# Attention and adapter over eight batches: feature-major input and output, a reordered pipeline and a paired key layout

## The diff under test

- The host hands x over feature major and takes the output back feature major, so the transposes of x and of the residual on TensorE go; the residual is added by VectorE at the end (`finish`), from x1 in SBUF and the up projection in PSUM.
- The output projection of a batch stands behind the scores of the next, and the key projection is split around attention.
- The key bias is written into PSUM by ScalarE ahead of the projection, which accumulates onto it.
- Keys and values are kept in pairs of heads (or of value elements): the innermost two are adjacent, the next pair 64 elements on.
- Values reach their blocks by four DMAs per batch; all key blocks are copied by ScalarE, both query halves are masked by GpSimd.
- Placing the probabilities and the output weights move from VectorE to ScalarE; demodulation of the output is applied in the residual.
- x and the rows have four buffers; the loop over batches is unrolled.

The core of the diff; removed lines are left out, as they stand in the kernel above.

```diff
+        xT = [sb(f"xT{i}", KC, N) for i in range(AHEAD)]
+        xb = [sb(f"xb{i}", KC, N) for i in range(2)]
+        row_bc = [sb(f"row_bc{i}", ROWS) for i in range(AHEAD)]
+        w_k = [sb(f"w_k{i}", KC, F) for i in range(2)]
         w_o = [sb(f"w_o{i}", KC, F) for i in range(2)]
+        w_down = [sb(f"w_down{i}", KC, HID) for i in range(3)]
+        w_up = [sb(f"w_up{i}", F) for i in range(3)]
+        out_sb = [sb(f"out_sb{i}", NT, KC, TOK) for i in range(2)]
+        keyT = sb("keyT", NB, HP, NR, PAIRS)
         key_q = sb("key_q", NB, NR, NU, H)
+        key_k = sb("key_k", NB, NA, HP, NR, PAIRS)
+        val = sb("val", NU, HP, NR, PAIRS)
+        val_k = sb("val_k", NA, NU, HP, NR, PAIRS)
         row_max = sb("row_max", NB, NQ * NA)
         probs = sb("probs", NQ, NA, NB, H)
...
+            def load_x(e):
+                if e >= AHEAD:
+                    sp.wait_ge(proj_mm, after(e - AHEAD, 2, 2))
+                    sp.wait_ge(xb_ready, after(e - AHEAD, 1, 1))
+                sp.dma_start(xT[e % AHEAD][:, :, :], x[e]).then_inc(x_in[e % AHEAD], 16)
...
+            def place_values(e):
+                sp.wait_ge(val_ready, after(e, 2, 2))
+                if e >= 1:
+                    sp.wait_ge(att_mm, after(e - 1, 2, 2))
+                else:
+                    sp.wait_ge(vals_zero, 1)
+                for a in range(NA):
+                    part = slice(a * 32, (a + 1) * 32)
+                    sp.dma_start(val_k[part, a].rearrange("p u x r l -> p (u x r l)"),
+                                 val[part].rearrange("p u x r l -> p (u x r l)")).then_inc(val_k_placed, 16)
+            def store_out(e):
+                for t in range(NT):
+                    sp.wait_ge(out_ready, after(e, 2, t + 1))
+                    sp.dma_start(out[e][:, t], out_sb[e % 2][:, t]).then_inc(out_free[e % 2], 16)
...
+            for e in range(B + 1):
+                if e + 3 < B:
+                    load_rows(e + 3)
+                    load_x(e + 3)
+                if e + 1 < B:
+                    place_values(e + 1)
+                if e >= 1:
+                    store_out(e - 1)
...
+            def set_written_bits():
+                for b in range(NB):
+                    for t in range(4):
+                        last = nc.tensor.matmul(ps_proj[:, b, t * P:(t + 1) * P], ident[:, :], ident[:, :],
+                                                is_transpose=True, start=(t == 0), stop=(t == 3), skip_group_check=True)
+                last.then_inc(bits_set, 1)
...
+            def project(e, b):
+                pe.wait_ge(x_in[e % AHEAD], dma_done(e, AHEAD))
+                pe.wait_ge(wk_ready, after(e, 1, 1))
+                pe.wait_ge(bias_ready, after(e, 1, 1))
+                for u in range(NU):
+                    t = b * NU + u
+                    for k in range(KC):
+                        last = nc.tensor.matmul(ps_proj[:, b, u * F:(u + 1) * F], xT[e % AHEAD][:, k, t * P:(t + 1) * P],
+                                                w_k[e % 2][:, k, :], start=False, stop=(k == KC - 1), skip_group_check=True)
+                last.then_inc(proj_mm, 1)
...
+                    pe.wait_ge(key_q_ready, after(e, 2, b + 1))
+                    pe.wait_ge(key_k_ready, after(e, 2, b + 1))
+                    if e >= 1:
+                        pe.wait_ge(probsT_ready, after(e - 1, 2, b + 1))
                     for q in range(NQ):
                         for c in range(NC_):
                             r = c * NQ + q
                             last = nc.tensor.matmul(
                                 ps_scores[c * SLOTS:(c + 1) * SLOTS, b, q].rearrange("p a j -> p (a j)"),
                                 key_q[:, b, r].rearrange("p u h -> p (u h)"),
+                                key_k[:, b, :, :, r].rearrange("p a x l -> p (a x) l"), start=True, stop=True)
                     last.then_inc(scores_mm, 1)
...
+            def attend(e):
+                pe.wait_ge(val_k_placed, 16 * NA * (e + 1))
+                if e >= 1:
+                    pe.wait_ge(x1_ready, after(e - 1, 2, 2))
                 for half in range(2):
+                    pe.wait_ge(probsT_ready, after(e, 2, half + 1))
                     for u in range(NU):
                         for q in range(half * QH, (half + 1) * QH):
                             for c in range(NC_):
                                 last = nc.tensor.matmul(
                                     ps_att[c * SLOTS:(c + 1) * SLOTS, u, q * KEYS:(q + 1) * KEYS],
                                     probsT[:, q, c, u].rearrange("p b h -> p (b h)"),
+                                    val_k[:, :, u, :, c * NQ + q], start=True, stop=True)
                         if half == 1:
...
+            def adapter_up(e):
+                pe.wait_ge(hid_ready, after(e, 1, 1))
+                if e >= 1:
+                    pe.wait_ge(out_ready, after(e - 1, 2, 2))
+                for m in range(KC):
+                    for t in range(NT):
+                        part = slice(t * HID, (t + 1) * HID)
+                        last = nc.tensor.matmul(ps_adapter[:, t, m * TOK:(m + 1) * TOK], w_up[e % 3][part, m * P:(m + 1) * P],
+                                                hid[part, :], start=True, stop=True)
+                        if m == KC - 1:
+                            last.then_inc(up_mm, 1)
...
+            for e in range(B + 1):
+                if e < B:
+                    scores(e)
+                if e >= 1:
+                    output_projection(e - 1)
+                if e < B:
+                    transpose_probs(e)
+                if e + 1 < B:
+                    project(e + 1, 0)
+                if e < B:
+                    attend(e)
+                if e + 1 < B:
+                    project(e + 1, 1)
+                if e >= 1:
+                    adapter_down(e - 1)
+                if e < B:
+                    transpose_att(e)
+                if e >= 1:
+                    adapter_up(e - 1)
...
+            def seed_bias(e):
+                if e >= 1:
+                    act.wait_ge(val_ready, after(e - 1, 2, 2))
+                    act.wait_ge(keyT_ready, after(e - 1, 2, 2))
                 else:
+                    act.wait_ge(k_bias_in, 16)
+                    act.wait_ge(bits_set, 1)
+                nc.scalar.activation(ps_proj[:, :, :].rearrange("p b (u f) -> p (b u) f", u=NU),
+                                     k_bias[:, :].unsqueeze(1).to_broadcast([P, TILES, F]), ACT.Copy).then_inc(bias_ready, 1)
...
+            def place_probs(e, half):
+                act.wait_ge(probsT_mm, after(e, 2, half + 1))
+                if e >= 1:
+                    act.wait_ge(att_mm, after(e - 1, 2, 2))
                 for b in range(NB):
+                    last = nc.scalar.activation(
+                        probsT[:, half * QH:(half + 1) * QH, :, :, b, :].rearrange("p q c u h -> p (q c u) h"),
+                        ps_scores[:, half].rearrange("p q a h -> p (q a) h"), ACT.Copy, scale=bit_mask[:, b:b + 1])
+                last.then_inc(probsT_ready, 1)
+            def output_weights(e):
+                if e == 0:
+                    act.wait_ge(style_ready, 2)
+                if e >= 2:
+                    act.wait_ge(oproj_mm, after(e - 2, 2, 2))
                 for k in range(KC):
+                    last = nc.scalar.activation(w_o[e % 2][:, k, :], wT[:, 1, k, :], ACT.Copy, scale=style[:, 1, k, e:e + 1])
+                last.then_inc(wo_ready, 1)
+            def residual_input(e):
+                act.wait_ge(x_in[e % AHEAD], dma_done(e, AHEAD))
+                if e >= 2:
+                    act.wait_ge(x1_ready, after(e - 2, 2, 2))
+                for m in range(KC):
+                    last = nc.scalar.activation(xb[e % 2][:, m, :], xT[e % AHEAD][:, m, :], ACT.Identity, bias=o_bias[:, m:m + 1])
+                last.then_inc(xb_ready, 1)
+            def spread_keys(e, b):
+                act.wait_ge(keyT_ready, after(e, 2, b + 1))
+                if e >= 1:
+                    act.wait_ge(scores_mm, after(e - 1, 2, 2))
+                for a in range(NA):
                     part = slice(a * 32, (a + 1) * 32)
+                    last = nc.scalar.activation(key_k[part, b, a], keyT[part, b], ACT.Copy)
+                last.then_inc(key_k_ready, 1)
...
+            for e in range(B + 1):
+                if e < B:
+                    exponentials(e, 0)
+                    exponentials(e, 1)
+                    place_probs(e, 0)
+                    place_probs(e, 1)
+                if e + 1 < B:
+                    spread_keys(e + 1, 0)
+                if e < B:
+                    output_weights(e)
+                    residual_input(e)
+                if e >= 1:
+                    hidden(e - 1)
+                if e + 1 < B:
+                    spread_keys(e + 1, 1)
+                if e < B:
+                    evacuate_attT(e)
+                if e + 2 < B:
```

(159 more changed lines are left out.)

458 lines of the change are left out of this document (120 added, 338 removed).

## What the kernel has to compute

```python
def modulated_linear(x, s, aff_w, aff_b, w, b):
    style = s @ aff_w.T + aff_b
    w_mod = w[None, :, :] * style[:, None, :]
    demod = jax.lax.rsqrt(jnp.sum(w_mod * w_mod, axis=2) + EPS)
    w_mod = w_mod * demod[:, :, None]
    return jnp.einsum('bni,boi->bno', x, w_mod) + b
...
# x (8, 512, 256), H = 16 heads, D = 16; attention is over the heads of one token
kx = modulated_linear(x, s, k_aff_w, k_aff_b, k_w, k_b).reshape(B, N, H, D)
q = k = v = kx
scores = jnp.einsum('bnhd,bnjd->bnhj', q, k) / math.sqrt(D)
A = jax.nn.softmax(scores, axis=-1)
out = jnp.einsum('bnhj,bnjd->bnhd', A, v).reshape(B, N, F)
x = x + modulated_linear(out, s, o_aff_w, o_aff_b, o_w, o_b)
...
w_down = down_project[None, :, :] * dg[:, None, :] + db[:, None, :]   # (256, 64) per batch
act = jax.nn.relu(jnp.einsum('bsd,bdh->bsh', x, w_down))
w_up = up_project[None, :, :] * ug[:, None, :] + ub[:, None, :]
up = jnp.einsum('bsh,bhd->bsd', act, w_up)
return x + (up + x)
```

## Baseline

| What | Value |
|---|---|
| Median of three runs | 203.7 us |
| Span of the profiled execution | 203.2 us |
| Busy share TensorE / VectorE / ScalarE / GpSimd | 81% / 80% / 57% / 24% |
| Busy from 90 to 114 us, TensorE / VectorE / ScalarE / GpSimd | 19.79 / 22.76 / 16.33 / 5.41 us |
| The chain that ended last | VectorE 54%, issue 13%, ScalarE 13%, TensorE 13% |
| TensorE per batch: output projection / key projection / scores / attention | 3.70 / 3.50 / 2.26 / 1.99 us |
| TensorE per batch: transposes of x / of the residual | 1.04 / 0.66 + 0.65 us |
| VectorE transpose of attention (128x512) | 698 ns |
| VectorE output weights per batch | 0.88 us |
| ScalarE key copy (32x512) / placement of probabilities (128x512) | 626 / 683 ns |
| GpSimd query product (128x512) | 1250 ns |
| Granted TensorE clock, 42 to 162 us | 1.00 |

### Profiler output for the unedited kernel

How to read it: one execution, slowest core, us unless ns; L and a number is a source line. 1 busy time by engine, 2 the same in 40 slices (tenths; PEclk the granted TensorE clock), 3 DMA queues, 4 the chain that set the end, 5 groups by cost and what they waited for, 6 DMA issues and landing times.

```text
span 203.2 us, 6364 instructions
## 1 busy us (share of the span) xinstructions
PE 165.6 (81%) x2664; PEld 120.5 (59%) x2664; DVE 163.0 (80%) x242; ACT 116.0 (57%) x177; POOL 48.0 (24%) x58
## 2 busy tenths in 40 slices
PE   0999577494899689977998699959996899669783
PEld 0996566343685458645865487537845684448432
DVE  0226999899899989998999899989999899982320
ACT  3343962266917693659455963687287909681302
POOL 8602241054003600270027002510152005400000
PEclk9999969999999999999999999999999999975997
DMA  6800190300010701070105210340135011001103
GB/s 177 315 0 0 37 299 13 116 5 3 2 55 3 248 26 54 1 236 34 52 0 178 93 51 0 105 166 1 51 74 197 0 52 50 5 0 55 53 3 103
DMA packets 10478, 14.80 MB, mean 73 GB/s; under 512 B 600, under 2 KB 8920, under 8 KB 10464
## 3 DMA queue, kind: packets, MB, share of 16 engines
q1 hardware_dynamic: 10032, 13.55, 20.4%
q10 hardware_dynamic: 432, 1.05, 1.3%
HBM read 10.36 MB, written 4.23 MB: 72 GB/s over the span
## 4 chain that ended last, share of the span: by engine, by line
DVE 54%; issue 13%; ACT 13%; PE 13%; DMA 4%; DVEq 1%; ACTq 0%; SPq 0%
DVE key_k L794 10%; DVE keyT L786 8%; ACT val_k L510 7%; DVE val L680 7%; DVE kx L778 5%; DVE att L759 5%; ACT probs L516 4%; DVE row_sum L716 4%; DMA x_sb<-in_x 4%; DVE probsT L708 3%; DVE att_n L771 3%; DVE w_k L740 3%; PE ps_att L354 2%; PE ps_adapter L423 2%; DVE row_inv L720 2%
## 5 line engine op out<-in xcount | busy, mean ns | idle before, releaser
L636 POOL TENSOR_TENSOR key_q<-keyT,bit_mask 128x512 f32<-128x512 f32 x16 | 20.0, 1250 | 121.0 <-DVE keyT L786 121.0
L510 ACT ACTIVATE val_k<-val 32x1024 f32<-32x1024 f32 x30 | 31.7, 1055 | 13.1 <-DVE val L680 12.5
L367 PE MATMUL ps_proj<-w_k,xT 128*128 128x256 f32 x128 | 33.1, 414 | 1.2 <-DVE w_k L740 1.2
L390 PE MATMUL ps_att<-attT,w_o 128*128 128x512 f32 x64 | 29.5, 604 | 1.6 <-ACT attT L560 1.6
L560 ACT ACTIVATE attT<-ps_att 128x512 f32<-128x512 f32 x16 | 8.8, 595 | 37.2 <-PE ps_att L382 37.2
L367 PEld LDWEIGHTS ps_proj<-w_k,xT 128*128 128x128 f32 x128 | 25.9, 208 | 5.6 <-issue 1.3
L794 DVE COPY key_k<-keyT 32x512 f32<-32x512 f32 x32 | 25.3, 792 | 0.8
L314 PEld LDWEIGHTS ps_scores<-key_k,key_q 128*32 128x32 f32 x1024 | 15.3, 110 | 9.3 <-issue 6.7
L390 PEld LDWEIGHTS ps_att<-attT,w_o 128*128 128x128 f32 x64 | 11.5, 189 | 15.4 <-issue 15.4
L554 ACT ACTIVATE key_k<-keyT 32x512 f32<-32x512 f32 x32 | 20.0, 626 | 0.6
L354 PE MATMUL ps_att<-val_k,probsT 128*32 128x64 f32 x1024 | 17.9, 230 | 2.5 <-issue 1.4
(11 more groups left out here) (68 smaller groups left out, 245.8 us busy)
## 6 DMA issues: line engine op xcount, KB each, us to landing
row_bc<-batch_rows SPq DMA_DIRECT2D x8, 576.0 KB, 4.7
x_sb<-in_x SPq DMA_DIRECT2D x8, 512.0 KB, 4.5
out<-out_sb SPq DMA_DIRECT2D x16, 256.0 KB, 2.2
adapter_sb<-in_adapter ACTq DMA_DIRECT2D x1, 513.0 KB, 7.4
wT<-in_wT ACTq DMA_DIRECT2D x2, 256.0 KB, 4.8
style_sb<-in_style SPq DMA_DIRECT2D x1, 262.0 KB, 4.0
k_bias<-in_k_b SPq DMA_DIRECT2D x1, 128.0 KB, 7.0
batch_rows<-rows SPq DMA_DIRECT2D x1, 36.0 KB
```

The lines of the kernel that those rows point to most:

```text
L367: last = nc.tensor.matmul(ps_proj[:, t // NU, (t % NU) * F:(t % NU + 1) * F], xT2[nxt.parity][:, k, t * P:(t + 1) * P], w_k[:, k, :], star ...
L390: last = nc.tensor.matmul(ps_att[:, m, :], w_o[cur.parity][:, k, m * P:(m + 1) * P], attT[:, k, :], start=(k == 0), stop=(k == KC - 1))
L510: nc.scalar.activation(val_k[part, :, :, a, :].rearrange("p u r d -> p (u r) d"), val[part].rearrange("p u r d -> p (u r) d"), ACT.Copy).t ...
L636: nc.gpsimd.tensor_tensor(key_q[:, b, :, 0, :], keyT[:, b], bit_mask[:, 0:1].unsqueeze(2).to_broadcast([P, NR, H]), ALU.mult).then_inc(key ...
```

## Timing with the edit

Change in run time: -17.4%.

| Kernel | Median us | Ratio to before | 95% interval |
|---|---|---|---|
| before | 203.3 | | |
| after | 167.2 (166.3 to 168.0) | 0.8255 | 0.8174 to 0.8336 |

What follows compares the result with a forecast made beforehand. VectorE's queue was taken to bound the kernel before; after the change, a chain of 16 to 17 us with handoffs beside TensorE's some 16 us gave 17 us per batch. So 8 x 4.2 = 34 us less, 170 us, range 160 to 183.

Steps and rivals of the forecast that it cites:

- 17 us per batch: Steady-state batch length forecast after the change, from 21.1 us before.
- the paired transposes: Four key and value transposes per batch: from 1.05 us each to near 0.70, leaving VectorE 14.3 us instead of 15.7.
- ScalarE was to have about 14 us: ScalarE's work per batch: eight key copies of 0.63 us, four placements, weights, residual input and bias, about 14 us.
- The DMAs that place the values: Placement of values by DMA: lands during scores and projection and stays off the path.
- The rival: Paired layout makes scores and attention three times as long: TensorE 24 us per batch, kernel about 227 us; slower, chance 0.05.
- a loop over four engines: Chain closing over a batch, attention transposes through keys, scores, output projection and placement to attention: about 15 us, 16 to 17 with handoffs.
- TensorE's some 16 us: TensorE's work per batch after losing the transposes of x and residual (about 2.4 us) and half of the up projection.
- the 4.2 that I multiplied: Gain in us per batch, taken over eight batches: 8 x 4.2 = 34 us less.
- the VectorE sum: VectorE per batch: copies, bias additions, placements and output weights removed, two final additions added; 5.4 us net, leaving 15.7 us.
- half of the up projection: Part of the up projection's time that TensorE was to lose per batch, beside about 2.4 us of transposes.

## Afterwards

### Why the prediction was right

**The cause.** Before, VectorE's queue set the batch: 19.9 us of instructions and the gaps between them in 21.1 us. With VectorE lightened alone the kernel before fell to 190.2 us, from 199.8 beside it, and to 19.2 us per batch, and there TensorE was busy for 18.5. With TensorE lightened alone it gained nothing (210.1 us against 199.7; the shortest batches took 21.4 us, at granted clock 0.92). The change lightens both, VectorE to 14.2 us and TensorE to 15.5 in the mean, and a batch takes 16.15 us. So the main cause is that VectorE's queue, which set the step, was shortened, and TensorE's, the next one, with it. In this order the 5.0 us per batch divide into 2.0 for VectorE alone (21.1 to 19.2), 2.0 for TensorE's shorter work (to 17.2, with the output projection in its old place and the waits filled) and 1.0 for the output projection's place behind the next scores (to 16.15). The middle part is what is left between two kernels that differ in more than TensorE's work, so it is argued; shown is that TensorE's work now counts: with the adapter's matmuls run twice, 1.7 us more, the shortest batch grew by 1.5 us. Over the seven steps from the first batch's scores to the last's the time fell from 150.0 to 114.0 us; the end gained 3.9 us more, the setup lost 1.2. These steps are read from one execution of each kernel; beside the other runs the kernel before took 199.7 to 199.8 us, and against that the gain is 32.5 us and not 36.

**What held.** I forecast 170 us (160 to 183) from 17 us per batch; 167.2 us and 16.15 were measured. VectorE was to keep 14.3 us if the paired transposes came near 0.70 us each; they took 0.70 and 0.68, and VectorE has 14.2 us in the mean of a batch. ScalarE was to have about 14 us and has 12.7 to 13.7 in the batches from 72.5 to 137.4 us. The DMAs that place the values landed in 2.6 us and no engine waited for them. The rival, that moving operands in pairs 64 elements apart would make scores and attention three times as long, did not come about: 227 ns against 220, and 219 against 230. The Trainium skill (SBUF — State Buffer, "Door 1: The DMA port swizzle") states that consecutive accesses to one 16-byte line of SBUF run at full bandwidth, with at least two hits needed per line, and that an access that crosses to a new line pays a penalty. Two adjacent fp32 elements are two hits, and these rows agree with the first part; no penalty for the new line of each pair shows in them. For the written side the kernel before, with VectorE lightened and the old layout kept, still shows 1.05 us per key transpose although it read PSUM as the new kernel does, so it is the layout, and not the source, that made them short.

**What missed.** The step that failed is what sets the batch after the change. I had a loop over four engines, from attention through the key copies, scores, output projection and placement back to attention, of 15 us and 16 to 17 with handoffs, and put TensorE's some 16 us beside it. It is TensorE's queue: 15.33 of 15.37 us busy in a short batch, 79% of the chain, and 1.5 us more in the shortest batch when 1.7 us of matmuls were added. That the loop's length lies close to TensorE's is luck, and so the time came out right. (21.1 less 17 is also 4.1 us and not the 4.2 that I multiplied, under 1 us over eight batches.)

The mean is 16.15 and not 15.4 mostly because, in every second of the last six batches, TensorE stands still in the middle of attention, with nothing in the profile's waits that it waits for:

```profile
81.35 1.73 PE L337 MATMUL ps_att<-val_k,probsT 128*32 128x64 f32 x105
84.32 0.55 PE L337 MATMUL ps_att<-val_k,probsT 128*32 128x64 f32 x23 [1.24 <-issue]
```

The page counts 20 instruction transfers on one DMA queue (11 before). In the trace one such transfer, of about 1 us, starts within the first 1.2 us of attention in each of the three batches that stall (at 81.6, 114.4 and 146.8 us; the stalls start near 83.1, 115.8 and 147.8), and the kernel before, a loop, has no such transfer and no such stall from 85 to 170 us. So a fetch of the unrolled program's instructions is the likeliest cause; but one that starts 1.0 us into attention at 66.5 us passes without a stall, and no run tried it. With the output projection in its own step and the waits filled the steps from the second batch on were even, 17.17 us each. What causes the stall stays open.

Two terms of the VectorE sum were off and cancelled, which is luck too. I subtracted from the length of the batch, 21.1 us, and not from VectorE's busy time in it, 19.9 (1.2 us too much); and the key weights, left as they were at 0.48 us each, took 0.98 (2 x 0.5 = 1.0 us too little).

**The order** was not in my sum. With the output projection put back into its own step alone the kernel took 221.2 us, slower than before the change; with the adapter and half of the key projection moved into the waits it took 175.1 us. So the place behind the next scores is worth 1 us per batch. An empty wait in TensorE's queue cost more than its length here: two of 2.5 us lengthened a batch from 16.15 to 23.9 us, as TensorE's busy time rose from 15.5 to 18.8 us at a granted clock of 0.86.

### To carry over

Read the busy time of every engine over one batch of the steady state and sort it: lightening the first engine gained only down to the second (21.1 to 19.2 us, with TensorE at 18.5), and the change that lightened both went below it. After such a change ask which queue is full by itself; a queue that is busy for 15.33 of 15.37 us leaves nothing to the order in that batch. When a matmul group is taken out, check that its place does not become a wait: with the transposes of the residual and most of those of x left out of the kernel before, a wait grew from 0.88 to 1.97 us, the granted clock fell to between 0.79 and 0.92 per batch, and less work took longer (210.1 us).

### What was not expected of the hardware

**The clock after a wait.** At granted clock 1.00 the output projection takes 3.67 us; with it put back into its own step, behind a wait of 2.48 us, it took 5.37, and the batch read 0.86, a mix of the clock's two levels, 1.2 and 2.4 GHz. Waits of 0.88 us before the transposes of the probabilities left the clock at 1.00 in the kernel before; with TensorE's transposes taken out they were 1.97 us, and the batches read 0.79 to 0.92. The Trainium skill (TensorE: Matmul & The Clock Gate, "What's actually happening") states that the array's clock is throttled unless activity releases it; the lengthened matmuls behind the waits agree with it.

**VectorE beside GpSimd.** The key weights are made by a multiply-multiply instruction of 128x256, twice per batch; the same line read its row from PSUM in setup, with GpSimd idle, and from SBUF later. Two rows after, and the one from SBUF before:

```profile
L619 DVE SCALAR_TENSOR_TENSOR w_k<-wT,style,row_bc x12: 671/984/1283, 40.2 to 122.2; 128x256 f32<-128x256 f32 x12
L619 DVE SCALAR_TENSOR_TENSOR w_k<-wT,style,ps_att x4: 473/473/479, 11.7 to 12.9; 128x256 f32<-128x256 f32 x4
```

```profile
L740 DVE SCALAR_TENSOR_TENSOR w_k<-wT,style,row_bc x12: 473/477/487, 56.1 to 162.2; 128x256 f32<-128x256 f32 x12
```

(Count, and least, median and greatest ns.) From SBUF it took 477 ns before, where GpSimd was idle at that point, and 984 now, where GpSimd's query products run beside it (103.14 to 105.18 us for one pair, the weights from 104.18 us). The Trainium skill (SBUF — State Buffer, "Who interferes with whom") states that a VectorE instruction with two SBUF inputs contends with a GpSimd instruction that reads SBUF; the two medians agree, though no run moved GpSimd's work alone.

**The up projection** has as many matmuls of the same size as before, yet half of the busy time:

```profile
L387 PE MATMUL ps_adapter<-hid,w_up 64*128 64x256 f32 x64 | 9.1, 402 | 0.5 <-ACT hid L511 0.5
```

```profile
L423 PE MATMUL ps_adapter<-w_up,hid 64*128 64x256 f32 x64 | 19.0, 419 | 0.0
```

The first row is after, the second before: one matmul takes as long as it did, so they now overlap. Each contracts over 64 partitions; before, neighbours used the same half of the partitions, now they alternate between the halves. The Trainium skill (TensorE: Matmul & The Clock Gate, "The mechanism") describes matmuls on different row tiles of the array overlapping; the halved busy time agrees, though no run changed the alternation alone. I had counted half of the up projection among what TensorE loses: the size was right, but no matmul is lost, and I had given no reason.
